# A two-layer gated cross-attention block on one core: plain products for the first values, a second place for raw weights, statistics moved ahead, and 24 leading transpositions

## What was changed

The first values (job 1) are made with 8 plain block products, 96 matmuls of 256 columns, into four banks (`FIRST_VALUES_BANK`), straight behind the first keys; ScalarE copies them out. The sums of value weight 0 come behind those of the second keys and are first used by job 3; the differences of the context are first used by job 2. The counts of products and parts (`nth`, `nth_part`) are adapted. The value weights of the last stages alternate between `vraw` and `vraw_odd`: the load of weight `SG + 1` is issued before the last values of layer 0 are stored, and that of `SG + e + 2` in stage `e`. On VectorE the last unpacking moves from the end of stage 7 to stage `e = 0`, the row statistics from `e = 2` to `e = 1`, and the first three normalised rows, with their scaling on ScalarE, to the middle of `e = 2`. Ahead of the first matmul TensorE transposes the identity 24 times into a bank that is overwritten later.

```diff
+        with ExitStack() as place:
+            place.enter_context(nc.sbuf_tensor("below_vraw_odd", [P, 4, 2, 512], fp32))
+            vraw_odd = place.enter_context(nc.sbuf_tensor("vraw_odd", [P, 8, 2, 256], fp32))
...
+        FIRST_VALUES_BANK = ((3, 4), (5, 7))
...
+        nth_part = lambda job: job - 1
+        raw_values = lambda v: vraw_odd if isinstance(v, int) and v > SG and (v - SG) % 2 else vraw
...
             def load_values_weight(s):
 
-                wait(sp, vw_lo_done, 3 * s)
-                sp.dma_start(vraw[:, A22:, :, :], wv0[s, :, :, :, :]).then_inc(vraw_in, 16)
+                if isinstance(s, int) and s == SG + 1:
+                    sp.wait_ge(t_lo_done, 8)
+                elif isinstance(s, int) and s > SG + 1:
+                    sp.wait_ge(vw_lo_done, 3 * (s - 1))
+                    sp.wait_ge(vraw_in, 16 * s)
+                else:
+                    wait(sp, vw_lo_done, 3 * s)
+                sp.dma_start(raw_values(s)[:, A22:, :, :], wv0[s, :, :, :, :]).then_inc(vraw_in, 16)
...
                 store_keys(s, 0)
+                if first:
+                    store_values(0, 0)
                 load_values_weight(s + 1)
                 if not last:
                     load_keys_weight(2 * s + 2)
-                store_values(s, 0)
+                if not first:
+                    store_values(s, 0)
...
             for e in range(EG):
                 if e == 0:
+                    load_values_weight(SG + 1)
                     store_values(SG - 1, 1)
                     sp.wait_ge(kw_lo_done, 2 * NG)
                     sp.dma_start(lnw_rows[:, :], lnw.to_broadcast([P, D])).then_inc(lnw_in, 16)
                     load_weight(0, 0)
                 else:
                     store_context(e - 1, 1)
-                if e < EG - 1:
-                    load_values_weight(SG + e + 1)
-                else:
+                if e < EG - 2:
+                    load_values_weight(SG + e + 2)
+                if e == EG - 1:
                     sp.wait_ge(vw_lo_done, 3 * (SG + EG))
                     load_weight(1, 0)
...
-            weight_sums(vraw, vraw_in, vsum_done, 0, 0)
-            pool.wait_ge(t_lo_done, 7)
+            pool.wait_ge(t_lo_done, 8)
 
             def projections(s):
                 last = isinstance(s, int) and s == SG - 1
                 weight_sums(kraw, kraw_in, ksum_done, 2 * s + 1, 2 * s)
+                if isinstance(s, int) and s == 0:
+                    weight_sums(vraw, vraw_in, vsum_done, 0, 0)
                 weight_sums(vraw, vraw_in, vsum_done, s + 1, s + 1)
...
-            values_weight(0, EARLY, 2)
-            difference_hi(T2)
+            act.wait_ge(vraw_in, 16)
+            nc.scalar.activation(vw_hi[:, A22:A12 + 1, :, :], vraw[:, A22:A12 + 1, :, :], ACT.Copy).then_inc(vw_hi_done, 1)
+            nc.scalar.activation(vw_hi[:, FIRST_A21, :, :], vraw[:, A21, :, :], ACT.Copy).then_inc(vw_hi_done, 1)
             first_keys(0, 0)
             first_keys(0, 1)
-            values_weight(0, MIDDLE, 5)
+            difference_hi(T2)
+            first_keys(1, 0)
+            first_keys(1, 1)
             difference_hi(T3)
             difference_hi(T1)
-            first_keys(1, 0)
-            first_keys(1, 1)
+
+            def first_values(n, u):
+
+                act.wait_ge(product_done, 4 + 2 * n + u + 1)
+                nc.scalar.activation(vout[:, n, u, :, :], by2(bank[FIRST_VALUES_BANK[n][u]][:, :]),
+                                     ACT.Copy).then_inc(((c11_done, c21_done), (c12_done, c22_done))[n][u], 1)
+
+            first_values(0, 0)
+            difference_hi(T4)
+            act.wait_ge(gate_in, 16)
+            nc.scalar.activation(tg[:, :], tg[:, :], ACT.Tanh).then_inc(tanh_done, 1)
+            keys_early(1)
+            first_values(0, 1)
+            first_values(1, 0)
+            keys_late(1)
+            first_values(1, 1)
 
             def projections(s):
                 first = isinstance(s, int) and s == 0
@@ -839,20 +874,19 @@
                     part2(s, 0)
                     values_weight(s, LAST, 4)
                     part4(s, 0)
-                part1(s, 1)
+                    part1(s, 1)
+                    quarter12(s, 0)
+                    keys_early(2 * s + 1)
+                    part2(s, 1)
+                    keys_late(2 * s + 1)
+                    part4(s, 1)
+                part1(s, 2)
                 if not first:
-                    quarter12(s, 0)
+                    quarter12(s, 1)
                 else:
-                    difference_hi(T4)
-                    values_weight(0, LAST, 4)
-                    act.wait_ge(gate_in, 16)
-                    nc.scalar.activation(tg[:, :], tg[:, :], ACT.Tanh).then_inc(tanh_done, 1)
-                keys_early(2 * s + 1)
-                part2(s, 1)
-                keys_late(2 * s + 1)
-                part4(s, 1)
-                part1(s, 2)
-                quarter12(s, 1)
+                    act.wait_ge(vsum_done, 4)
+                    act.wait_ge(product_done, 8)
+                    nc.scalar.activation(vw_hi[:, S2:S4 + 1, :, :], vraw[:, S2:S4 + 1, :, :], ACT.Copy).then_inc(vw_hi_done, 1)
                 part2(s, 2)
                 part4(s, 2)
                 part1(s, 3)
@@ -872,6 +906,9 @@
...
@@ -886,9 +923,6 @@
                 if e == EG - 1:
                     first_weight(0)
                 part4(e, 5)
-                if e == EG - 2:
-                    for b in range(3):
-                        scaled_rows(b)
...
             context_lo(0, 0, 1)
             context_lo(1, 0, 2)
             context_lo(0, 1, 3)
-            dve.wait_ge(ctx_in[0], 16)
-            dve.wait_ge(ctx_in[1], 16)
+            context_lo(1, 1, 4)
+            low_part(vw_lo[:, A22:A12 + 1, :, :], vraw[:, A22:A12 + 1, :, :], vw_hi[:, A22:A12 + 1, :, :], vw_hi_done, 1, vw_lo_done)
+            low_part(vw_lo[:, FIRST_A21, :, :], vraw[:, A21, :, :], vw_hi[:, FIRST_A21, :, :], vw_hi_done, 2, vw_lo_done)
+            for p in range(4):
+                dve.wait_ge(ctx_in[p], 16)
             difference(T1, craw[:, 1, :, :], craw[:, 0, :, :])
-            context_lo(1, 1, 4)
-            dve.wait_ge(ctx_in[3], 16)
             dve.wait_ge(diff_done, 1)
             difference(T2, craw[:, 3, :, :], traw[:, T1, :, :])
-            values_weight_lo(0, EARLY)
             difference(T3, craw[:, 3, :, :], craw[:, 1, :, :])
             difference_lo(T2, 5)
-            values_weight_lo(0, MIDDLE)
             difference_lo(T3, 6)
-            difference_lo(T1, 7)
-            dve.wait_ge(ctx_in[2], 16)
             dve.wait_ge(diff_done, 2)
             difference(T4, craw[:, 2, :, :], traw[:, T2, :, :])
+            difference_lo(T1, 7)
+            difference_lo(T4, 8)
...
             def projections(s):
                 first = isinstance(s, int) and s == 0
@@ -1307,19 +1340,19 @@
                     quarter21(s - 1, 3)
                     quarter22(s, 0)
                     values_weight_lo(s, LAST)
-                unpack_part(s, 0)
-                quarter11(s, 1)
-                if not first:
+                    unpack_part(s, 0)
+                    quarter11(s, 1)
                     quarter21(s, 0)
-                else:
-                    difference_lo(T4, 8)
-                    values_weight_lo(0, LAST)
                 keys_early_lo(2 * s + 1)
                 keys_late_lo(2 * s + 1)
-                quarter22(s, 1)
-                unpack_part(s, 1)
+                if not first:
+                    quarter22(s, 1)
+                    unpack_part(s, 1)
                 quarter11(s, 2)
-                quarter21(s, 1)
+                if not first:
+                    quarter21(s, 1)
+                else:
+                    low_part(vw_lo[:, S2:S4 + 1, :, :], vraw[:, S2:S4 + 1, :, :], vw_hi[:, S2:S4 + 1, :, :], vw_hi_done, 3, vw_lo_done)
                 quarter22(s, 2)
                 unpack_part(s, 2)
...
             def context_projections(e):
                 values_weight_lo(SG + e, MIDDLE)
@@ -1357,10 +1391,17 @@
                 quarter21(*((e - 1, 5) if e else (SG - 1, 3)))
                 values_weight_lo(SG + e, LAST)
                 quarter22(e, 4)
-                if e == 2:
+                if e == 0:
+                    unpack(3, "mask add")
+                if e == 1:
                     row_stats(0, 0)
                     row_stats(0, 1)
+                if e == EG - 2:
+                    dve.wait_ge(lnw_in, 16)
+                    for b in range(3):
+                        normed_rows(0, b)
                 if e == EG - 1:
+                    dve.wait_ge(vw_lo_done, 3 * (SG + EG))
                     transposed_lo(0, 0)
                     transposed_lo(0, 1)
                     normed_rows(0, 3)
@@ -1373,10 +1414,7 @@
                 if e == EG - 1:
                     first_weight_lo(0)
                 quarter22(e, 5)
-                if e == EG - 2:
```

(78 more changed lines are left out.)

## The program it belongs to

```python
x = x + tanh(g_xattn[0]) * xattn0(layernorm(x), ctx, mask, bias, ln_weight, w_q, w_k, w_v, w_out)
x = x + tanh(g_ffn[0])   * ffn0(layernorm(x), qweight, lut4, lut8, bias)
x = x + tanh(g_xattn[1]) * xattn1(layernorm(x), ctx, Wq, Wk, Wv, Wo, q_norm_w, k_norm_w)
x = x + tanh(g_ffn[1])   * ffn1(layernorm(x), weight, bias)

# xattn0, 32 heads of 128: its keys and values
h_k = ctx @ w_k.T        # (8, 128, 4096)
h_v = ctx @ w_v.T        # (8, 128, 4096)
# xattn1, 8 heads of 128 for keys and values, over [ctx, x]
k = concat(ctx, x) @ Wk; v = concat(ctx, x) @ Wv
```

## Baseline

| | before |
|---|---|
| time, median of 3 (lowest to highest) | 1749.66 us (1747.58 to 1750.08) |
| profiled execution: time, span | 1750.18 us, 1748.2 us |
| TensorE matmuls busy | 1677.6 us, 96% |
| VectorE busy | 1219.4 us, 70% |
| ScalarE busy | 990.3 us, 57% |
| GpSimd busy | 602.3 us, 34% |
| chain that ended last, TensorE / VectorE / ScalarE / DMA | 82% / 9% / 3% / 2% |

### Its profile

How to read it: one execution, slowest core, us unless ns; L and a number is a source line. 1 busy time by engine, 2 the same in 40 slices (tenths; PEclk the granted TensorE clock), 3 DMA queues, 4 the chain that set the end, 5 groups by cost and what they waited for, 6 DMA issues and landing times.

```text
span 1748.2 us, 30756 instructions
## 1 busy us (share of the span) xinstructions
PE 1677.6 (96%) x10179; PEld 1482.1 (85%) x10179; DVE 1219.4 (70%) x2261; ACT 990.3 (57%) x2524; POOL 602.3 (34%) x584
## 2 busy tenths in 40 slices
PE   7999999989899999999997799999999999999998
PEld 6999999988778888888875688888888888888887
DVE  6444447557787777777777876777677777777676
ACT  4344344335766777676664266666666666666663
POOL 4222223201344343433423433333333333333343
PEclk9999999999999999999999999999999999999999
DMA  6444344444223333333322011111111111111001
GB/s 232 154 156 156 144 172 152 172 136 151 88 94 101 107 111 108 110 97 122 97 86 87 26 50 36 49 37 48 36 45 36 37 47 36 48 36 33 19 7 49
DMA packets 80591, 153.31 MB, mean 88 GB/s; under 512 B 6544, under 2 KB 58128, under 8 KB 76944
## 3 DMA queue, kind: packets, MB, share of 16 engines
q1 hardware_dynamic: 80528, 152.50, 25.8%
HBM read 108.43 MB, written 44.04 MB: 87 GB/s over the span
## 4 chain that ended last, share of the span: by engine, by line
PE 82%; DVE 9%; ACT 3%; issue 2%; DMA 2%; POOL 1%; SPq 0%; DVEq 0%; ACTq 0%; POOLq 0%
PE bank L1925 20%; PE bank L1877 15%; PE bank L1879 14%; PE bank L1878 14%; PE bank L2082 7%; PE bank L2293 3%; PE bank L2137 2%; PE bank L2040 2%; PE bank L2319 2%; PE bank L2191 1%; DMA vraw<-wv 1%; PE bank L2028 1%; DVE qw_lo L1216 1%; DVE residual L1434 1%; DVE residual L1436 1%
## 5 line engine op out<-in xcount | busy, mean ns | idle before, releaser
L1877 PE MATMUL bank<-w_hi,xt_hi 128*128 (+2 forms) x512 | 178.0, 348 | 2.7 <-issue 1.2
L710 POOL TENSOR_TENSOR p<-p,rn 128x512 f32<-128x512 f32 x128 | 133.2, 1041 | 121.8 <-DVE rn L1755 118.6
L1879 PE MATMUL bank<-w_hi,xt_lo 128*128 (+2 forms) x512 | 172.6, 337 | 0.0
L1878 PE MATMUL bank<-w_lo,xt_hi 128*128 (+2 forms) x512 | 171.3, 335 | 0.0
L651 POOL TENSOR_TENSOR pr<-pr,rn 128x512 f32<-128x512 f32 x64 | 66.6, 1041 | 301.2 <-DVE rn L1444 301.2
L1098 ACT ACTIVATE p<-bank,nb,q_r 128x256 f32<-128x256 f32 x256 | 141.0, 562 | 6.5 <-DVE nb L1750 4.1
L580 POOL TENSOR_TENSOR q_r<-q_ms,half 128x4 f32<-128x4 f32 x64 | 64.4, 1007 | 191.2 <-DVE q_ms L1730 191.2
L977 ACT ACTIVATE pr<-sc,nmax 128x128 f32<-128x128 f32 x256 | 99.8, 391 | 50.1 <-DVE nmax L1429 50.1
L1877 PE MATMUL bank<-w0o_hi,ot_hi 128*128 128x512 f32 x256 | 107.5, 420 | 17.6 <-DVE residual L1436 17.6
L1925 PE MATMUL bank<-vw_hi,t_hi 128*128 128x256 f32 x384 | 109.9, 286 | 8.1 <-DVE vw_lo L1216 3.3
L1925 PE MATMUL bank<-vw_hi,t_lo 128*128 128x256 f32 x384 | 109.7, 286 | 0.0
(11 more groups left out here) (267 smaller groups left out, 5534.1 us busy)
## 6 DMA issues: line engine op xcount, KB each, us to landing
stage<-w SPq DMA_DIRECT2D x35, 512.0 KB, 3.2
keys_of_layer<-kout SPq DMA_DIRECT2D x16, 1024.0 KB, 4.2
values_of_layer<-vout SPq DMA_DIRECT2D x16, 1024.0 KB, 4.8
kt<-keys_of_layer SPq DMA_DIRECT2D x64, 256.0 KB, 3.2
vs<-values_of_layer SPq DMA_DIRECT2D x64, 256.0 KB, 2.8
vraw<-wv SPq DMA_DIRECT2D x12, 1024.0 KB, 6.7
kraw<-wk SPq DMA_DIRECT2D x16, 512.0 KB, 5.2
stage0o<-w SPq DMA_DIRECT2D x16, 512.0 KB, 4.2
```

Of the source, the lines that this page charges most:

```text
L710: pool.tensor_tensor(p1[:, half_p:half_p + 2, :], p1[:, half_p:half_p + 2, :], rn1[:, half_p:half_p + 2].unsqueeze(2).to_broadcast([P, 2, ...
L1877: nc.tensor.matmul(out_ap, l_hi, r_hi, start=(c == 0), stop=False)
L1878: nc.tensor.matmul(out_ap, l_hi, r_lo, start=False, stop=False)
L1879: op = nc.tensor.matmul(out_ap, l_lo, r_hi, start=False, stop=(c == n - 1))
```

## Expected

TensorE was taken to set the pace where the change acts; 1749.7 less 2.7 us (start) and 9.2 us (context) gave 1737.8 us, with small context waits also going 1737 us, range 1730 to 1745 us.

## Timing with the edit

Change in run time: -0.36%.

The changed kernel takes 1742.55 us (median of 6 runs, 1740.03 to 1746.54) against 1749.54 us before (6 runs, 1747.58 to 1750.08): ratio 0.9964, 95% interval 0.9952 to 0.9976. In a second comparison it took 1744.10 us (10 runs) against 1749.39 us (13 runs), ratio 0.9968 (0.9959 to 0.9978). The profiled execution of the first took 1746.54 us, with a span of 1744.7 us.

The account below looks back on a forecast made before the run.

Parts of the forecast that it names:

- the context stages gain 9.2 us: Context projections: second raw place and earlier statistics remove 7.0 us idle and about 3.4 us slow clock, less some 1.2 us.
- some 0.8 us of small waits: Context: small waits also go, taking the forecast time from 1737.8 to 1737 us.
- the start gains 2.7 us: First 40 us: 8.4 us removed, less 1.4 us of added matmuls and 4.3 us of new waits, net 2.7 us.
- nothing changes behind them: After the start and the context projections: what comes later is hardly touched.
- the moved unpacking and statistics were to give back 1.2 us: Context, VectorE: the moved work costs some 1.2 us of the gain there.
- 8.4 us of removed waits and slow clock: Start: 1.9 us by transpositions, idle 2.92 and 1.89 us gone, 1.7 us of lowered clock gone.
- 1.4 us for 12 more matmuls: Start, TensorE: 96 matmuls instead of 84, about 12 x 0.12 = 1.4 us lost.
- 4.3 us for two new waits: Start, TensorE: some 2.9 us for the second keys, about 1.4 us for the later sums of the values.
- the 1.7 us that the forecast took as won: Start: lowered clock of 0.83 over 10 us, behind the idle 2.92 and 1.89 us, goes with them; 1.7 us gained.
- the 1.9 us: Start, first four matmuls: 24 transpositions run while TensorE waits 6.85 us for data remove about 1.9 us of slow matmuls.

## Looking back

### Why the forecast's direction was right and half of its gain was missing

The forecast had three parts: the context stages gain 9.2 us, with some 0.8 us of small waits on top; the start gains 2.7 us; nothing changes behind them. It gave 1737 us; measured were 1742.55 and 1744.10 us. The context half came out; the start lost time instead of gaining it, and that is the whole of the missing gain.

The changed kernel was profiled twice, once in each comparison. Below, "the copy in stage 1" is ScalarE's copy of the fourth partial result of the first keys made in stage 1. All kernels have it, and whatever the start of the kernel wins or loses has been won or lost by then: from it to the same copy in stage 7 every profile takes 255.8 us.

**The context stages: right in cause and in sum.** Before, TensorE's timeline has these two waits:

```profile
354.82 0.58 PE L1925 MATMUL bank<-vw_hi,ct_hi 128*128 128x256 f32 x1 [4.44 <-DVE vw_lo L1216]
...
406.06 0.39 PE L1925 MATMUL bank<-vw_hi,t_hi 128*128 128x256 f32 x1 [2.56 <-DVE vw_lo L1216]
```

TensorE lost 4.44 us waiting for the low part of a value weight whose one raw place was being filled again, 2.56 us where statistics and normalised rows stood before a low part on VectorE, and the lowered clock behind both. With the second raw place and the earlier statistics the context stages took 82.57 and 82.21 us instead of 92.81, 10.2 and 10.6 us less. With this half alone the kernel took 1738.24 us, 11.0 us less than before (ratio 0.9936, 0.9919 to 0.9953). Two smaller terms missed and nearly cancelled, which is luck: the moved unpacking and statistics were to give back 1.2 us, but the only new wait is one of 0.70 us before 382.86 us; and the small waits, to go for about 0.8 us, stayed as large in sum (0.77, 0.26 and 0.40 us before; 0.25, 0.25, 0.70 and 0.25 us in the changed kernel). The gain is then the 7.0 us of the two waits and 3.2 to 3.6 us of slow clock.

**The start: wrong, and in its sign.** The forecast summed 8.4 us of removed waits and slow clock against 1.4 us for 12 more matmuls and 4.3 us for two new waits. With this half alone the kernel took 1751.34 us, 2.1 us more than before (ratio 1.0013, 1.0004 to 1.0023), and in the two profiles of the changed kernel the copy in stage 1 comes 5.90 and 3.96 us later than before. ScalarE's timeline, before and then changed (first profile):

```profile
63.51 0.60 ACT L803 ACTIVATE kout<-bank 128x512 f32<-128x512 f32 x1 [1.17 <-PE bank L1925]
```

```profile
69.41 0.60 ACT L821 ACTIVATE kout<-bank 128x512 f32<-128x512 f32 x1 [1.20 <-PE bank L1963]
```

Step by step:

The two forecast waits came, smaller than forecast: 2.45 us before 35.16 us for the low part of the second keys, instead of 2.9, and 0.61 us before 40.17 us, instead of 1.4. That the first came out so near is partly luck: GpSimd's sums for the second keys ended at 31.29 us, 0.9 us sooner than forecast, and ScalarE and VectorE then took 3.8 us instead of 2.8, as VectorE's low part ran 1.0 us longer beside GpSimd's sums of value weight 0, which had been put there. And this wait brought the lowered clock with it: between 30 and 40 us it was 0.83 as before, so the 1.7 us that the forecast took as won were not. TensorE's timeline at the end of the next keys' first two products, before (the first matmul behind them) and then changed (the last of them, done at about 54.75 us):

```profile
56.36 0.28 PE L1925 MATMUL bank<-vw_hi,ct_hi 128*128 128x256 f32 x1
```

```profile
54.52 0.40 PE L1963 MATMUL bank<-ct_hi,kw_lo 128*128 128x512 f32 x1
```

Up to here the start was still 1.6 us ahead.

The step that failed came after it. The forecast followed the late sums of value weight 0 to the next matmul that uses them, and no further. They also hold back the next load. This is the main cause of the missing gain, and the timelines of the changed kernel show it, SyncE first (the loads of value weight 1 and of the third keys' weight):

```profile
41.90 0.34 SPq L392 DMA_DIRECT2D vraw<-wv  x1
42.28 0.43 SPq L381 DMA_DIRECT2D kraw<-wk  x1
```

then GpSimd (first sum of value weight 1, last sum of the third keys):

```profile
47.99 1.30 POOL L616 TENSOR_TENSOR vraw<-vraw 128x512 f32<-128x512 f32 x1 [10.40 <-DMA vraw<-wv]
...
55.89 0.72 POOL L621 TENSOR_TENSOR kraw<-kraw 128x256 f32<-128x256 f32 x1
```

then ScalarE (high part of the third keys, high part of the values, and the copy that TensorE needs):

```profile
56.64 1.27 ACT L787 ACTIVATE kw_hi<-kraw 128x1280 fp32r<-128x1280 f32 x1 [6.34 <-POOL kraw L621]
57.82 1.04 ACT L796 ACTIVATE vw_hi<-vraw 128x1024 fp32r<-128x1024 f32 x1
58.77 0.58 ACT L821 ACTIVATE vout<-bank 128x512 f32<-128x512 f32 x1
```

then TensorE:

```profile
59.40 0.58 PE L1963 MATMUL bank<-vw_hi,ct_hi 128*128 128x256 f32 x1 [4.47 <-ACT vout L821]
```

and this, for comparison, is SyncE's load of value weight 1 in the kernel before:

```profile
31.68 0.33 SPq L379 DMA_DIRECT2D vraw<-wv  x1
```

The raw place is free only when the low parts of value weight 0 are made, and these now wait for its sums: the load starts at 41.90 us instead of 31.68. GpSimd works in order and has the third keys' sums behind those of value weight 1; ScalarE works in order too and has the copy that frees TensorE's result, whose data was ready at about 52 us, behind the high parts of the third keys and of value weight 1. ScalarE stood idle 6.34 us, TensorE 4.47 us (before 59.40 us). The lowered clock after it, 0.72 between 60 and 70 us, made the work up to the copy take 10.01 us (59.40 to 69.41) instead of 7.15 (56.36 to 63.51), 2.86 us more. Pause and clock turn 1.6 us ahead into 5.9 us behind.

That this chain makes the difference is shown by loading and summing the third keys ahead of value weight 1, with no earlier load of value weight 1: the pause near 59 us and the slow stretch behind it vanish, the copy comes at 63.73 us, and the kernel takes 1737.39 us (ratio to before 0.9929, 0.9912 to 0.9945). That this is close to the 1737 us forecast for the change itself is luck: even so the start gains nothing (the copy came at 63.51 us before), where 2.7 us were forecast. The context stages alone brought 11.0 us instead of 10.0, which fills part of the gap. The run moved the third keys' load and their sums together; which of the two is needed was not tried.

**The transpositions: the 1.9 us exist, but not on the path.** The first keys do end earlier: their last group starts at 17.51 and 17.13 us in the two profiles instead of 19.05, 1.5 and 1.9 us sooner. What releases TensorE later is VectorE's low parts and GpSimd's sums, which do not wait for the first keys: without the transpositions (one run, 1741.47 us) the wait near 35 us disappeared altogether and the copy in stage 1 came at 67.28 us, against 67.47 us with them. The time gained at 18 us is waited away by 40 us.

**Behind the context: right.** From the last context stage to the end all profiles took 1334.4 to 1337.2 us; the kernel before took 1336.0.

Left open: why the start half alone cost only 2.1 us in the whole although its stage 1 was 3.9 us late. In its profile the unchanged context stages took 90.78 us instead of 92.81, with a wait of 2.95 us instead of 4.44 for the reloaded raw place, which was there 9.1 us after its load was issued (344.25 to 353.31 us) instead of 11.4 us (339.45 to 350.89 us); what makes this reload land sooner was not tried.

### What to carry to other kernels

When work is put later, follow it to everything that waits for it, the reuse of its buffer and the next load above all, and then down each in-order queue behind that load: here an unrelated copy on ScalarE, two engines away, stopped TensorE. A gain on an engine counts only up to the next wait that something else ends; look for that wait before pricing a warm-up. Judge two halves of a change apart, at an instruction that all kernels share: here 10 us won and 4 to 6 us lost looked like one moderate gain.

### What the runs showed of the hardware

In the first profile of the changed kernel a pause of TensorE of 2.45 us, after it had run without one since 1.54 us, was followed by half speed: behind it matmuls of 512 columns started 0.43 us apart for about 3 us, then 0.23 us. The 4.47 us pause was followed by matmuls of 256 columns 0.21 us apart instead of 0.12 for over 5 us, so that the clock cost 2.86 us on top of the pause. The Trainium skill, TensorE: Matmul & The Clock Gate, section "What's actually happening", gives an idle array half of 2.4 GHz; these two spacings, about twice the usual ones, agree. But the length of a pause did not decide it. With the third keys' load and sums put ahead, TensorE paused 3.04 us and went on at full speed; half speed came only behind the next pause, of 2.02 us. TensorE's timeline of that kernel, after the first pause and after the second:

```profile
36.60 0.40 PE L1967 MATMUL bank<-t_hi,kw_hi 128*128 128x512 f32 x1
...
41.94 0.63 PE L1967 MATMUL bank<-t_hi,kw_hi 128*128 128x512 f32 x1
```

Without the transpositions a pause of 1.98 us before 39.51 us, the first since TensorE began, was followed by full speed, and in the second profile of the changed kernel half speed began 1.5 us after the end of a pause of 2.35 us. So in these runs the length of a pause does not tell by itself what comes behind it.

GpSimd's third sum of value weight 0 took 2.41 us, its neighbours 1.26 and 1.27; VectorE made a low part from 32.62 us, for 2.48 us instead of the usual 1.49. Timeline of GpSimd, then of VectorE, in the changed kernel:

```profile
32.50 1.26 POOL L617 TENSOR_TENSOR vraw<-vraw 128x512 f32<-128x512 f32 x1
33.83 2.41 POOL L619 TENSOR_TENSOR vraw<-vraw 128x512 f32<-128x512 f32 x1
36.33 1.27 POOL L621 TENSOR_TENSOR vraw<-vraw 128x512 f32<-128x512 f32 x1
```

```profile
32.62 2.48 DVE L1250 TENSOR_TENSOR kw_lo<-kraw,kw_hi 128x1280 fp32r<-128x1280 f32 x1 [4.28 <-ACT kw_hi L787]
...
57.94 1.49 DVE L1250 TENSOR_TENSOR kw_lo<-kraw,kw_hi 128x1280 fp32r<-128x1280 f32 x1 [6.84 <-ACT kw_hi L787]
```

The one that began second ran longer. GpSimd's sum from 32.50 us was under way when VectorE began, and took its usual time, while VectorE took 1.0 us more; GpSimd's next sum, from 33.83 us, began while VectorE was still busy, and took 1.1 us more. VectorE's instruction is the low part of the second keys for which TensorE waited until 35.16 us, so that wait holds this 1.0 us. The Trainium skill, Trainium Architecture — The Big Picture, section "What this means for kernel authors", says that VectorE and GpSimd lock a shared pair of ports against each other; the three instructions here, of which the later one each time took about 1 us longer, agree.
